# A four-layer graph network on one core: the first half of the heat layer in products of 512 columns, three kernel blocks joined, and the order in both GRUs changed

## The edit

The three blocks of layer 1 become one block without barriers between its parts. The opening sends its score transposes after 20 of the 32 products of the first remaining node sum, loads the first row ahead, holds three hidden buffers, and puts the first row score ahead of the groups. Both GRUs have two buffers for the biased hidden gate. In the node GRU the unit rows are turned after the gates and after turn_back, and GpSimd normalises a group after the roots of the next one. In the heat layer's first half, a tile of `x` is stationary and 512 columns of a row block of the matrix move, adding up over all 32 tiles in all eight banks; ScalarE then copies the banks, TensorE transposes them, and VectorE scales them into the spectrum. The second half keeps its products.

```diff
-                self.tr, self.hb, self.tz, self.n = work
+                self.tr, self.tz, self.n = work[:3]
+                self.hb = work[3:]
...
                 act.wait_ge(self.s_h, q + 1)
-                if q >= 1:
-                    act.wait_ge(self.s_o, q)
-                nc.scalar.activation(self.hb, ps[:, 1, :], ACT.Identity, bias=self.bias[:, 3:4]).then_inc(self.s_hb, 1)
+                if q >= 2:
+                    act.wait_ge(self.s_o, q - 1)
+                nc.scalar.activation(self.hb[q % 2], ps[:, 1, :], ACT.Identity, bias=self.bias[:, 3:4]).then_inc(self.s_hb, 1)
 
...
                 act.wait_ge(self.s_z, q + 1)
+                if q >= 1:
+                    act.wait_ge(self.s_c, 3 * q)
                 nc.scalar.activation(self.tz, ps[:, 2, :], ACT.Tanh, scale=0.5, bias=self.bias[:, 1:2]).then_inc(self.s_tz, 1)
...
                 dve.wait_ge(self.s_tr, q + 1)
                 dve.wait_ge(self.s_hb, q + 1)
-                nc.vector.scalar_tensor_tensor(out=self.hb, in0=self.tr, scalar=1.0, in1=self.hb, op0=ALU.add,
+                nc.vector.scalar_tensor_tensor(out=self.hb[q % 2], in0=self.tr, scalar=1.0, in1=self.hb[q % 2], op0=ALU.add,
                                                op1=ALU.mult).then_inc(self.s_c, 1)
                 dve.wait_ge(self.s_c, 3 * q + 1)
                 dve.wait_ge(self.s_i, q + 1)
-                nc.vector.scalar_tensor_tensor(out=self.n, in0=self.hb, scalar=0.5, in1=ps[:, 3, :], op0=ALU.mult,
+                if q >= 1:
+                    dve.wait_ge(self.s_o, q)
+                nc.vector.scalar_tensor_tensor(out=self.n, in0=self.hb[q % 2], scalar=0.5, in1=ps[:, 3, :], op0=ALU.mult,
                                                op1=ALU.add).then_inc(self.s_v, 1)
 
             def mix(self, dve, q):
...
+                    def ns_product(pe, t, u, bank, start=0, stop=NT):
+                        for j in range(start, stop):
                             last = nc.tensor.matmul(ps[:, bank, 0:P], x[:, j * P:(j + 1) * P],
                                                     ring[u][:, j * P:(j + 1) * P], start=(j == 0), stop=(j == NT - 1))
-                        last.then_inc(s_ns, 1)
-
...
+                        def first_row(signed):
+                            if signed:
+                                sp.wait_ge(s_pn, NT)
+                            sp.dma_start(row[:, 0:N], adj[0:P, :]).then_inc(s_row[0], 16)
+                        either_way(sp, load, then=first_row)
...
+                    FIRST = 1024
+                    hid = [masked[:, FIRST + 512 + i * 512:FIRST + 1024 + i * 512] for i in range(3)]
+                    rest = masked[:, FIRST + 2048:]
+                    wih, whh = rest[:, 0:384], rest[:, 384:768]
+                    braw, bias = rest[:, 768:774], rest[:, 776:780]
+                    work = [chunks[:, HALF + i * 512:HALF + (i + 1) * 512] for i in range(4)] + [masked[:, FIRST:FIRST + 512]]
...
+                    edge = Gru("edge", ns_group, lambda q: hid[q % 3], wih, whh, bias, work, ns_group)
...
+                    def open_sync(sp):
+                        sp.wait_ge(s_pn, NT)
+                        sp.dma_start(wih, t_in["edge_WihT"]).then_inc(s_in, 16)
+                        sp.dma_start(whh, t_in["edge_WhhT"]).then_inc(s_in, 16)
+                        sp.dma_start(braw, t_in["edge_b"].rearrange("a (k p) -> p (a k)", p=P),
+                                     allow_slow_non_contiguous=True).then_inc(s_in, 16)
+
+                        def hidden(q):
+                            sp.dma_start(hid[q % 3], xT_dram[:, q * 512:(q + 1) * 512]).then_inc(s_hid[q % 3], 16)
+                        for q in range(3):
+                            hidden(q)
+                        sp.wait_ge(s_esc, 1)
+                        sp.dma_start(row[:, N:2 * N], adj[P:2 * P, :]).then_inc(s_row[1], 16)
+                        sp.wait_ge(s_ec, 2)
+                        for s in (2, 0, 1):
+                            sp.dma_start(e_dram[s * HEADS:(s + 1) * HEADS, :].rearrange("h (t p) -> (h t) p", p=P),
+                                         e_rows[0:HEADS * NT, s * P:(s + 1) * P]).then_inc(s_wr[s // 2], 16)
+                        sp.wait_ge(s_wr[1], 16)
+                        for h in range(HEADS):
+                            sp.wait_ge(s_ns, NT - RING + h + 1)
+                            sp.dma_start(ebc[:, h * N:(h + 1) * N],
+                                         e_dram[2 * HEADS + h:2 * HEADS + h + 1, :]
+                                         .broadcast_to([P, N])).then_inc(s_ebc[h], 16)
+                        sp.dma_start(blk[0][:, 0:FIRST], adjT[0][:, 0:FIRST]).then_inc(s_at[0], 16)
+                        for q in range(GROUPS):
+                            sp.wait_ge(edge.s_o, q + 1)
+                            sp.dma_start(edge_dram[:, q * 512:(q + 1) * 512], ns_group(q)).then_inc(s_dn, 16)
+                            if q + 3 < GROUPS:
+                                hidden(q + 3)
+                        sp.dma_start(blk[0][:, FIRST:], adjT[0][:, FIRST:]).then_inc(s_rest, 16)
+                        sp.wait_ge(s_dn, 16 * GROUPS)
+                        sp.dma_start(blk[1][:, :], adjT[1]).then_inc(s_at[1], 16)
+
+                    def open_gpsimd(pool):
+                        for b in range(LEVELS):
...
+                    def open_tensor(pe):
+                        BREAK = 20
+                        for n in range(TAIL):
+                            t = NT - TAIL + n
+                            if n == 0:
+                                ns_product(pe, t, t % RING, 4, 0, BREAK)
+                                pe.wait_ge(s_esc, 1)
+                                nc.tensor.transpose(ps[0:HEADS * NT, 6, 0:P], esc[:, 0:HEADS * NT], ident[:, :])
+                                nc.tensor.transpose(ps[0:HEADS * NT, 6, P:2 * P], esc[:, HEADS * NT:], ident[:, :])\
+                                    .then_inc(s_row_e, 1)
+                                pe.wait_ge(s_ends, 1)
+                                nc.tensor.transpose(ps[0:2 * HEADS, 7, 0:P], ends, ident[:, :]).then_inc(s_endsT, 1)
+                                ns_product(pe, t, t % RING, 4, BREAK)
+                                pe.wait_ge(s_all, 1)
+                                nc.tensor.matmul(ps[:, 7, 0:2 * HEADS], every[0:2 * HEADS, :],
+                                                 ident[0:2 * HEADS, 0:2 * HEADS], start=True, stop=True)\
+                                    .then_inc(s_same, 1)
+                            else:
                                 ns_product(pe, t, t % RING, 4 + n)
-                                if n == 0:
-                                    pe.wait_ge(s_esc, 1)
-                                    nc.tensor.transpose(ps[0:HEADS * NT, 6, 0:P], esc[:, 0:HEADS * NT], ident[:, :])
-                                    nc.tensor.transpose(ps[0:HEADS * NT, 6, P:2 * P], esc[:, HEADS * NT:], ident[:, :])\
-                                        .then_inc(s_row_e, 1)
-                                    pe.wait_ge(s_ends, 1)
-                                    nc.tensor.transpose(ps[0:2 * HEADS, 7, 0:P], ends, ident[:, :]).then_inc(s_endsT, 1)
-                            pe.wait_ge(s_all, 1)
-                            nc.tensor.matmul(ps[:, 7, 0:2 * HEADS], every[0:2 * HEADS, :],
-                                             ident[0:2 * HEADS, 0:2 * HEADS], start=True, stop=True).then_inc(s_same, 1)
-                            pe.wait_ge(s_in, 48)
-                            pe.wait_ge(s_nsr, NT)
-                            for q in range(GROUPS):
-                                pe.wait_ge(s_hid[q % 2], 16 * (q // 2 + 1))
-                                edge.gates(pe, q)
-                                if q == 0:
-                                    pe.wait_ge(s_e, HEADS)
-                                    pe.wait_ge(s_ec, 2)
-                                    for k in range(4):
...
+                            if q < len(EARLY):
+                                t, h = EARLY[q]
+                                row_sum(act, t, t, h)
+                            if q == 5:
+                                max_row(act, 0, 0)
...
+                    def open_vector(dve):
+                        link = Chain(dve, s_c)
...
+                        def early(n):
+                            t, h = EARLY[n]
+                            if h == 0:
+                                row_diagonal(dve, t, t)
+                            if t == 0:
+                                dve.wait_ge(s_ebc[h], 16)
+                                if h < SLOTS:
+                                    dve.wait_ge(s_ns, NT)
+                            row_ready(dve, t, h)
+                            row_scores(t, t, h)
+
+                        early(0)
+                        for q in range(GROUPS):
+                            edge.candidate(dve, q)
```

(187 more changed lines are left out.)

585 lines of the change are left out of this document (264 added, 321 removed).

## The program it belongs to

```
# layer 0: x + D^-1/2 (adj + I) D^-1/2 (x W.T + b)
# layer 1 (x is h, adj is node_adj and edge_adj; norm = adj without its diagonal)
node_support = node_adj_norm @ h
edge_output  = _gru_cell(node_support, h, edge_Wih, edge_Whh, edge_bih, edge_bhh)
edge_support = (sum over 3 heads of _gat_head(h, node_adj_norm, edge_adj_norm, gat_W[i], gat_a[i])) / 3
node_output  = _gru_cell(edge_support, h, node_Wih, node_Whh, node_bih, node_bhh)
return de[:, None] * edge_output + dn[:, None] * node_output      # de, dn: diagonals

# _gru_cell: r = sigmoid(ir + hr); z = sigmoid(iz + hz); n = tanh(inn + r * hn)
#            return (1.0 - z) * n + z * hstate
# _gat_head: scores from (adj > 0) @ hW and (adj < 0) @ hW, a softmax over each row, att * edge_adj @ hW

# layer 2: A = softmax-like weights of exp(8 tanh(b cos(x_i, x_j) / 8)) * adj;  A @ x @ W.T + bias
# layer 3 (heat):
x_spec = jnp.einsum('nk,nc->kc', evecs, x)          # evecs is adj
coefs  = jnp.exp(-evals * t_eff)[:, None]
out    = jnp.einsum('nk,kc->nc', evecs, coefs * x_spec)
```

## Where the time went without the edit

| | |
|---|---|
| median of three runs | 2752.18 us (2748.99 to 2753.23) |
| profiled execution, its own time | 2750.96 us |
| span of its trace | 2749.2 us |
| busy: TensorE, VectorE, ScalarE, GpSimd | 2533.4, 1609.7, 1296.4, 730.5 us |
| mean granted TensorE clock | 0.962 |
| granted clock 740 to 760 us, 1800 to 1820 us, 2300 to 2500 us | 0.59, 0.62, 1.00 |
| edge GRU: first gate product of two neighbouring groups begins at | 692.34 and 702.20 us |
| edge GRU: one VectorE operation on 512 columns | 0.69 us |
| row score on VectorE (128 x 4096) | 4.42 us |

### Profiler output for the unedited kernel

How to read it: one execution, slowest core, us unless ns; L and a number is a source line. 1 busy time by engine, 2 the same in 40 slices (tenths; PEclk the granted TensorE clock), 3 DMA queues, 4 the chain that set the end, 5 groups by cost and what they waited for, 6 DMA issues and landing times. The chain is left out here.

```text
span 2749.2 us, 56120 instructions
## 1 busy us (share of the span) xinstructions
PE 2533.4 (92%) x23341; PEld 2434.8 (89%) x23341; DVE 1609.7 (59%) x2395; ACT 1296.4 (47%) x1429; POOL 730.5 (27%) x920
## 2 busy tenths in 40 slices
PE   4889889998679999999999996679999999999999
PEld 3889879996379999999999994379999999999999
DVE  5884423334689999999999974434444442001434
ACT  4673130002668888888888872245555551000000
POOL 2552000003165656666565611420000000000000
PEclk8999979998889999999999998789999999999999
DMA  9595457676334343433434313033343346878885
GB/s 373 222 341 204 163 220 262 259 265 232 122 116 165 125 185 125 164 145 143 167 125 185 126 64 133 31 154 130 146 153 141 134 153 245 294 290 302 299 302 193
DMA packets 58384, 522.09 MB, mean 190 GB/s; under 512 B 8320, under 2 KB 18080, under 8 KB 27808
## 3 DMA queue, kind: packets, MB, share of 16 engines
q1 hardware_dynamic: 53664, 518.47, 50.7%
q10 hardware_dynamic: 4608, 2.10, 0.3%
HBM read 509.91 MB, written 10.63 MB: 189 GB/s over the span
## 5 line engine op out<-in xcount | busy, mean ns | idle before, releaser
L1215 PE MATMUL banks<-hW,region 128*128 128x128 f32 x6144 | 771.7, 279 | 0.0
L1215 PEld LDWEIGHTS banks<-hW,region 128*128 128x128 f32 x6144 | 719.2, 193 | 0.0
L1162 DVE SCALAR_TENSOR_TENSOR region<-banks,region 128x1024 f32<-128x1024 f32 x384 | 452.1, 1215 | 25.9 <-ACT banks L1254 23.5
L1254 ACT ACTIVATE banks<-banks 128x1024 f32<-128x1024 f32 x384 | 382.1, 1007 | 118.0 <-PE banks L1205 116.6
L875 POOL TENSOR_SCALAR row<-row 128x1024 f32<-128x1024 f32 x128 | 358.9, 2813 | 271.9 <-DMA row<-in_adj_dram 266.5
L843 DVE CUSTOM_DVE_ANT_0 region<-row,ebc 128x4096 f32<-128x4096 f32 x96 | 424.2, 4419 | 0.2 <-DVE row L834 0.2
L853 ACT ACTIVATE region<-region,stats 128x4096 f32<-128x4096 f32 x96 | 355.5, 3703 | 0.0
L1859 DVE TENSOR_TENSOR wgt<-expd,blk 128x1024 f32<-128x1024 f32 x128 | 156.8, 1225 | 254.8 <-ACT expd L1742 229.8
L1205 PE MATMUL banks<-mrow,prow 128*128 128x128 bf16 x3072 | 236.4, 220 | 39.9 <-DVE region L1162 29.4
L1614 PE MATMUL banks<-xw_ones,wgt 128*128 128x129 f32 x2048 | 257.2, 278 | 3.3 <-DVE wgt L1859 3.3
L1603 PE MATMUL banks<-xhT 128*128 (+1 forms) x2048 | 251.6, 276 | 0.0
(11 more groups left out here) (262 smaller groups left out, 2539.2 us busy)
## 6 DMA issues: line engine op xcount, KB each, us to landing
blk<-in_adjT_blk_dram SPq DMA_DIRECT2D x64, 2048.0 KB, 7.8
region<-in_adjT_blk_dram SPq DMA_DIRECT2D x58, 2048.0 KB, 7.8
row<-in_adj_dram SPq DMA_DIRECT2D x32, 2048.0 KB, 9.3
blk<-in_adj_cols_dram SPq DMA_DIRECT2D x32, 2048.0 KB, 7.7
ebc<-in_adjT_blk_dram SPq DMA_DIRECT2D x27, 2048.0 KB, 7.8
row<-in_adjT_blk_dram SPq DMA_DIRECT2D x7, 2048.0 KB, 10.0
hW<-in_adjT_blk_dram SPq DMA_DIRECT2D x3, 2048.0 KB, 13.7
ebc<-e_spill SPq DMA_DIRECT2D x3, 2048.0 KB, 12.5
```

Source lines behind the costliest of these rows:

```text
L1162: nc.vector.scalar_tensor_tensor(out=wgt[q % WGT][:, :], in0=ps[:, 2 * (q % BANKS):2 * (q % BANKS) + 2, :] .rearrange("p a c -> p (a c)"), ...
L1215: last = nc.tensor.matmul(ps[:, 6 + u, h * D:(h + 1) * D], wgt[q % WGT][:, k * P:(k + 1) * P], hW[:, (j * HEADS + h) * D:(j * HEADS + h + ...
L1254: nc.scalar.activation(at, at, ACT.Exp).then_inc(s_r, 1)
```

## On the chip

Faster: a run takes 1.8% less time than it did.

The changed kernel takes 2702.18 us (2699.37 to 2705.17) against 2751.2 us for the kernel before on the same chip: ratio 0.9822, 95% interval 0.9805 to 0.9839, 49 us less. The span of its trace is 2703.3 us, 45.9 us less than the 2749.2 us of before.

What follows compares the result with a forecast made beforehand. Bounds: edge gates waiting for hidden state, then VectorE; the opening's barrier; the node GRU's unit-row loop. Edge GRU 11, opening 7, node GRU 28 and heat 2 sum to 48 us saved: 2704 us, 2688 to 2726.

Steps and rivals of the forecast that it cites:

- this loop: Node GRU: unit rows, their transposes, gates, turn_back, residual and mix keep neighbouring groups 15.05 us apart; new order removes unit rows.
- The node GRU's size: Node GRU: VectorE's work, GpSimd's roots and the gates allow 10 to 11 us a group; 7 groups give 28 us.
- Edge GRU: Edge GRU: three buffers remove the 4.44 us wait for hidden state, VectorE sets the pace, one row score moves; 11 us.
- the group's work on VectorE: Edge GRU: seven operations of 0.7 us and a row score of 4.42 us, about 9 us a group against nearly 10.
- The opening: Opening: barrier held VectorE 10.35 us before the scores; one block and score transposes inside the first tail product give 7 us.
- The wait for the third row's mask: Third attention row: the 20.26 us wait stays, since the mask's load still follows the edge stores in the queue.
- Heat: Heat layer: 256 products of 512 columns save about 9 us; with the hand-over's cost, 2 us enter the sum.
- the hand-over: Heat layer, between halves: copies, transposes and 32 scalings of 0.351 us cost 7 us exposed, as TensorE also loses its clock.

## Afterwards

### Why the prediction was right, and which of its sizes were not

**The main cause.** The kernel became 49 us faster (ratio 0.9822, 0.9805 to 0.9839), and the order of work in the node GRU made most of it. Before, TensorE turned the unit rows of an earlier group ahead of the gates, and these rows were the last thing that VectorE made in a group; so one loop ran through VectorE, the transposes, all gates, and back to VectorE, 15.05 us in one group and 14.86 to 16.44 us in five. The chain of waits of the kernel before shows a turn of it, from the unit rows (line 1796) through their transposes (1568) and the gates (510 to 521) to the residual (1775):

```profile
1732.87 1.04 DVE node_xhat L1796 x4
1733.95 1.11 PE banks L1568 x4
1735.07 1.71 PE banks L510 x2
1736.78 1.71 PE banks L511 x2
...
1744.11 1.14 DVE x L1775 x4
```

With the unit rows turned after the gates and after turn_back, the transposes of the finished output, the stage fell from 132.6 to 97.25 us. With that order alone put back, on TensorE and ScalarE, the kernel took 2730.25 us, 28 us more than the changed kernel, and the stage 126.4 us; with the node GRU's part alone in the kernel before it took 2717.8 us and the stage 97.1 us. The other 6.2 us of the stage came with the second buffer for the biased hidden gate and with GpSimd's later normalising: with one buffer again the stage took 99.3 us, and the later normalising was not undone alone. The prediction named this loop, its 15.05 us, and the order as what opens it. The new order also kept the clock up. In the old loop TensorE waited 5.9 us for the unit rows, was granted 0.50 (1.2 GHz) from 1735 to 1740 us, and took 1.71 us for each of the first gate products; with the order put back it was granted 0.51 from 1720 to 1725 us and took 1.71 us again. In the changed kernel it was granted 1.00 (2.4 GHz) from 1735 to 1745 us and took 0.86 us a product.

**The node GRU's size was too small: 28 us forecast, 35.4 us measured.** The forecast took seven steps from 15.05 us down to 10 or 11 us each and named three engines as bounds together. The later groups do take 10.19 us, and the bound is GpSimd alone: with three quarters of its normalising left out, groups came 7.55 us apart and the kernel took 2688.08 us. But the first groups run ahead of GpSimd. The timeline of the changed kernel shows the ends of the fourth to seventh group:

```profile
1715.96 0.83 DVE L1842 TENSOR_TENSOR node_outT<-node_outT,blk 128x512 f32<-128x512 f32 x1
...
1723.56 0.69 DVE L1842 TENSOR_TENSOR node_outT<-node_outT,blk 128x512 f32<-128x512 f32 x1
...
1732.06 0.69 DVE L1842 TENSOR_TENSOR node_outT<-node_outT,blk 128x512 f32<-128x512 f32 x1
...
1742.25 0.69 DVE L1842 TENSOR_TENSOR node_outT<-node_outT,blk 128x512 f32<-128x512 f32 x1
```

The steps are 7.60, 8.50 and 10.19 us: VectorE runs ahead until GpSimd's backlog stops it. The sum charged one pace to all seven steps, and neither kernel kept one. From the first residual to the last the seven steps took 91.35 us before, five of 14.86 to 16.44 us and two of 6.4 and 6.7 us, and 59.32 us after: 32.0 us less. Another 1.2 us came ahead of the first residual and 2.2 us behind the last. The backlog is not free: GpSimd is on the chain of waits without a break from 1700 to 1772 us, 15 us behind the start of the last residual, and the stage ends at 1781.29 us.

**Edge GRU: the size came out, one of its steps did not.** The forecast was 11 us, for gates that no longer wait for their hidden state once there is a third buffer; from the first candidate to the last output the edge GRU went from 69.8 to 58.2 us, 11.6 us. With two hidden buffers again it took 64.8 us and TensorE waited 18.1 us for the hidden state, so the third buffer gives 6.6 us of it, as the forecast had it in kind. With one buffer for the biased hidden gate it took 63.1 us, so that buffer is worth 4.9 us; the forecast gave it nothing here. The stretch also holds five row scores of 4.42 us and not six, as the first was moved ahead of it; no run undid that alone, so its share is not shown. The wrong step is the group's work on VectorE: five operations of 0.69 us and a row score, not seven, and the later groups with a score stand 7.73 us apart (the second candidate steps at 696.97, 704.70 and 712.42 us), not 9 us. That 11 us came out with this pace 1.3 us too long is partly luck.

**The opening was mis-sized: 7 us forecast, 1.8 us measured.** The forecast put the whole wait of 10.35 us ahead of the scores down to the barrier, and gave the moved row score no price. The barrier went, but 7.08 us of that wait stayed, now for a copy of ScalarE, so the scores began only 2.6 us earlier (640.05 instead of 642.63 us). The first candidate came 1.8 us earlier (669.70 instead of 671.46 us): the first row score now lies ahead of it on VectorE, waited 2.90 us for the broadcast of the scores and took 4.43 us. VectorE's other waits between the scores and the first candidate fell from 14.68 to 4.96 us. In the five other traces of the joined block the scores begin at 637.4 to 639.2 us and the first candidate 3.8 to 4.9 us earlier than before, so the size differs between executions, but stays below 7 us.

**The wait for the third row's mask stayed, as forecast, but grew from 20.26 to 26.83 us.** VectorE got there earlier than the mask could. What counts is the load: it left 13.7 us earlier (731.16 instead of 744.83 us), since the queue came to it earlier, and the attention's first work behind the mask began 12.35 us earlier. So the opening and the edge GRU, forecast at 18 us together, ended 13.3 us earlier (727.94 instead of 741.26 us) and passed on 12.35 us.

**The attention gave back 5.9 us, which no step of the forecast held.** Some 4 us of it lie in two of the last tiles, whose outputs left 30.66 and 21.37 us after the ones ahead, against 28.12 and 19.83 us before. TensorE stood there for VectorE:

```profile
1581.21 1.04 PE L1221 MATMUL banks<-mrow,prow 128*128 128x128 bf16 x8 [2.73 <-DVE region L1178]
```

The same 2.73 us shows in the traces of the runs with two hidden buffers and with one biased buffer, and steps of 28.4 to 28.8 and 19.85 us in those with the node order, the heat layer or the normalising altered, whose attention is the same code. VectorE had waited 3.30 us for a small operation of GpSimd some 7 us ahead of that, behind a row mask. What decides between the two was not tried and stays open. The rest of the 5.9 us is no more than the spread between executions: without the 4 us the attention took 923.2 to 925.0 us in the three traces just named, and 921.8 and 924.3 us in the kernel before and in that kernel with the node GRU's part alone.

**Heat: the products came out, the hand-over did not.** Forecast were 9 us saved by the 512-column products; the first half took 219.75 us where 1024 products of 128 columns take 228.7 us, 8.95 us less. For the hand-over between the halves (copies, transposes, scalings) 7 us were forecast and 4.75 us measured, so the layer gave 4.2 us and not 2 us. The wrong step is that TensorE would lose its clock there. The busy times by stretch (length; PE, PEld, DVE, ACT, POOL busy us with counts; granted clock; DMA) around the hand-over:

```profile
2380.00:2460.00 80.00, 80.00 (x188) 35.52 (x187) 0.00 (x0) 0.00 (x0) 0.00 (x0) 1.00 0.84 304
2460.00:2480.00 20.00, 19.32 (x142) 16.08 (x142) 11.22 (x47) 4.02 (x8) 0.00 (x0) 1.00 0.63 231
```

TensorE idles 0.68 us in all, and the granted clock stays at 1.00, the level of 2.4 GHz. The transposes fill the time of ScalarE's copies, and the 32 scalings, 8.4 us of VectorE, run beside transposes and the first products. The forecast counted the scalings among what is exposed. With the whole old heat layer put back the kernel took 2703.07 us (ratio 0.9831, 0.9814 to 0.9849): 4.2 us are too few for the times, and the statement rests on the traces, where the layer takes 458.8 us with the new half and 462.9 us with the old.

**The sum.** Forecast 48 us: 18 + 28 + 2. Measured in the spans 45.9 us: 12.35 - 5.86 + 35.37 - 0.13 + 4.17. The total came out close because the node GRU's surplus covered what the opening and the attention fell short of; that these errors cancelled is luck, while the main step, the node GRU's loop, was right.

### What to carry to other kernels

When the chain of waits runs through two engines in turn, look for an item on it that the next step does not need, and let the engine issue it behind what the next step does need; here that was worth more than any faster product. Then add up what each other engine does in one turn: the new pace is the largest of these sums, but only from the turn on in which its backlog has grown past the slack; what is left of the backlog is worked off behind the last turn. A gain ahead of a load in a queue is worth what the load gains, not what the compute gains.

### What the runs showed of the hardware

GpSimd's small operations slow down beside VectorE. The timeline of the changed kernel in the node GRU:

```profile
1730.61 0.69 DVE L562 SCALAR_TENSOR_TENSOR node_work<-node_work 128x512 f32<-128x512 f32 x1
1730.71 0.65 POOL L1744 TENSOR_TENSOR node_roots<-node_roots 128x8 f32<-128x8 f32 x1
1731.33 0.69 DVE L565 SCALAR_TENSOR_TENSOR node_outT<-node_work 128x512 f32<-128x512 f32 x1
1731.44 0.65 POOL L1745 TENSOR_TENSOR node_roots<-node_roots 128x8 f32<-128x8 f32 x1
...
1733.17 0.20 POOL L1744 TENSOR_TENSOR node_roots<-node_roots 128x8 f32<-128x8 f32 x1
1733.45 0.20 POOL L1745 TENSOR_TENSOR node_roots<-node_roots 128x8 f32<-128x8 f32 x1
```

An operation on eight elements a partition takes 0.20 us when VectorE is idle and 0.65 us when VectorE runs operations on 512 columns with two operands in SBUF; each slow one ends just after one of these. Four such slow operations in a turn make about 1.8 us of the 10.19 us on the chain. The Trainium skill, page "SBUF — State Buffer", section "Who interferes with whom", has it that a VectorE instruction with two SBUF inputs contends with a GpSimd instruction that reads SBUF. The trace agrees: 0.65 us against 0.20 us for the same line.

An fp32 product of 512 columns took 0.858 us (219.75 us for 256), and one of 128 columns 0.223 us (457.40 us for 2048): 3.84 times the time for four times the columns. So, at these two widths, wide products alone save only 4% of a stream of fp32 products that never waits.
